# First attention: stored maxima laid under two more key tiles, and one tile of values issued earlier

### What does this kernel compute?

```python
heads, dim_head = (16, 64)
q = ln_lat @ Wq                      # 2 x 1024 queries
kv = jnp.concatenate([xn, ln_lat], axis=1) @ Wkv   # 77 + 1024 keys and values
k, v = jnp.split(kv, 2, axis=-1)
weight = jnp.einsum('bhld,bhnd->bhln', q * scale, k * scale)
weight = jnp.where(full_mask[:, None, None, :], weight, neg)
weight = jax.nn.softmax(weight, axis=-1)
out = jnp.einsum('bhln,bhnd->bhld', weight, v)
x = x + out.transpose(0, 2, 1, 3).reshape(b, l, heads * dim_head) @ Wout
```

### What was edited?

Tiles 6 and 7 join the tiles under which ScalarE lays the maxima: tile 6 is laid after the exponential of tile 4, tile 7 after that of tile 5. As before, the first lay after an exponential waits until that exponential is complete. For these tiles TensorE leaves out the fourth product and waits for the lay. The values of tile 3 are issued before the scores of tile 7 and no longer after the last `max` jobs.

```diff
-LAY_AFTER = {3: (4, 5), 6: (8,)}
+LAY_AFTER = {3: (4, 5), 4: (6,), 5: (7,), 6: (8,)}
 LAID = tuple(t for after in LAY_AFTER.values() for t in after)
...
-    second = [("inv", 0), ("cmax", 0), ("cmax", 1), s[4], *m[8:10], s[5], *m[10:12], *k[1], s[6], *m[12:14], s[7], *m[14:16], *v[3:7]]
+    second = [("inv", 0), ("cmax", 0), ("cmax", 1), s[4], *m[8:10], s[5], *m[10:12], *k[1], s[6], *m[12:14], v[3], s[7], *m[14:16], *v[4:7]]
```

### What does the profiler show before the change?

One profiled execution on the slowest core, in us unless ns is written; L12 is line 12 of the kernel. 1 busy time (PEld: TensorE's weight loads), 2 busy tenths in 40 slices (PEclk: granted clock), 3 DMA queues, 4 the chain that ended last, 5 costly groups with the idle time before them and its releaser, 6 DMA issues. The chain is left out here.

```text
span 1498.3 us, 22308 instructions
## 1 busy us (share of the span) xinstructions
PE 1301.3 (87%) x8410; PEld 800.2 (53%) x8421; DVE 1008.0 (67%) x1794; ACT 784.7 (52%) x1019; POOL 718.5 (48%) x326
## 2 busy tenths in 40 slices
PE   5959999999999999999999999979999667679118
PEld 4735555555555555555555555537666545468018
DVE  6256677676677677677566666674687599466984
ACT  5225555555555555555455555546455545448753
POOL 3406767766766767767766667652100234101000
PEclk9979999999999999999999999999999789999559
DMA  5440000000000000000000000004000100000001
GB/s 209 178 131 1 16 17 1 16 17 1 16 16 1 16 16 1 16 16 1 16 16 1 16 16 1 1 25 165 1 1 1 35 1 2 1 0 0 0 0 57
DMA packets 38171, 39.15 MB, mean 26 GB/s; under 512 B 2606, under 2 KB 34714, under 8 KB 38068
## 3 DMA queue, kind: packets, MB, share of 16 engines
q1 hardware_dynamic: 38068, 37.75, 7.6%
HBM read 26.49 MB, written 11.12 MB: 25 GB/s over the span
## 5 line engine op out<-in xcount | busy, mean ns | idle before, releaser
L625 POOL TENSOR_TENSOR att_acc<-att_acc,att_probs 128x1024 f32<-128x1024 f32 (+1 forms) x224 | 541.1, 2415 | 80.5 <-ACT att_probs L681 46.0
L753 DVE TENSOR_REDUCE att_mx<-att_side 128x1 f32<-128x512 f32 x528 | 339.6, 685 | 57.2 <-PE att_side L871 50.8
L681 ACT ACTIVATE att_probs<-att_sc 128x1024 f32<-128x1024 f32 x256 | 262.2, 1025 | 117.5 <-PE att_sc L927 113.4
L939 PE MATMUL att_po<-att_probs,att_v 128*64 128x512 f32 (+1 forms) x1152 | 268.4, 601 | 0.0
L620 POOL TENSOR_TENSOR att_acc<-att_probs 128x1024 f32<-128x1024 f32 x32 | 76.4, 2388 | 216.8 <-ACT att_probs L681 216.8
L939 PEld LDWEIGHTS att_po<-att_probs,att_v 128*64 128x64 f32 (+1 forms) x1152 | 74.2, 136 | 134.9 <-issue 119.2
L871 PE MATMUL att_side<-att_kh,att_qh 64*128 64x512 f32 x528 | 126.5, 465 | 17.1 <-DVE att_mx L753 12.6
L779 DVE SCALAR_TENSOR_TENSOR res_x<-att_side,att_o_inv,res_x 128x256 f32<-128x256 f32 x264 | 115.6, 479 | 30.9 <-PE att_side L910 20.6
L927 PE MATMUL att_sc<-att_qh,att_kh 64*128 64x512 f32 (+1 forms) x576 | 128.2, 430 | 1.0 <-ACT att_probs L681 1.0
L927 PE MATMUL att_sc<-att_qh,att_kl 64*128 64x512 f32 (+1 forms) x576 | 117.8, 394 | 0.0
L927 PE MATMUL att_sc<-att_ql,att_kh 64*128 64x512 f32 (+1 forms) x576 | 116.6, 390 | 0.0
(11 more groups left out here) (325 smaller groups left out, 2605.9 us busy)
## 6 DMA issues: line engine op xcount, KB each, us to landing
v_scratch<-val_vs SPq DMA_DIRECT2D x16, 512.0 KB
att_v<-v_scratch SPq DMA_DIRECT2D x16, 512.0 KB
moe_raw<-w_upT SPq DMA_DIRECT2D x2, 1408.0 KB, 10.0
res_x<-x SPq DMA_DIRECT2D x4, 512.0 KB, 5.9
moe_raw<-w_downT SPq DMA_DIRECT2D x2, 1024.0 KB, 6.3
out<-res_x SPq DMA_DIRECT2D x4, 512.0 KB, 3.1
att_qm<-att_maxrow SPq DMA_DIRECT2D x66, 2.0 KB
wv_raw<-L_xattn_Wkv SPq DMA_DIRECT2D x1, 1024.0 KB
```

The source lines that it names most:

```text
L625: nc.gpsimd.tensor_tensor(a[0:rows, :, :], a[0:rows, :, :], slot[0:rows, :, :], ALU.add).then_inc(acc_done, 1)
L681: nc.scalar.activation(dst, src, ACT.Exp).then_inc(exp_done, 1)
L753: nc.vector.tensor_reduce(mx[:, 4 * head + tile, half:half + 1], bank[:, :], AX.X, ALU.max).then_inc(side_done, 1)
L939: last = pe.matmul(po[rows_of[h], :], v[j // 2][0:rows, t, rows_of[h]], pr[0:rows, h, :], start=(t == 0), stop=(t == NKT - 1), skip_group_ ...
```

### How fast was the old version?

| | |
|---|---|
| time, median of 3 runs (lowest to highest) | 1500.11 us (1498.15 to 1503.22) |
| profiled execution: its time, its span | 1500.07 us, 1498.3 us |
| TensorE busy | 1301.3 us (87%) |
| VectorE busy | 1008.0 us (67%) |
| ScalarE busy | 784.7 us (52%) |
| GpSimd busy | 718.5 us (48%) |
| 100 to 950 us (inside the first attention), TensorE busy | 824.85 of 850 us |
| the same stretch, ScalarE busy | 464.43 of 850 us |
| the same stretch, granted clock | 1.00 |

### What did the forecast say?

It took TensorE to bound the first attention, with VectorE's reductions partly setting the pace in the changed section. Odd units lose and even units gain, 16 x 0.24 - 16 x 0.16 = +1.3 us, giving 1501.4 us, range 1494 to 1509.

### Did it help?

The edit hardly moved the run time (+0.2%).

| | before | after |
|---|---|---|
| time, median of 20 runs (lowest to highest), us | 1501.14 (1498.15 to 1506.64) | 1504.01 (1502.22 to 1506.09) |
| ratio, 95% interval | | 1.002 (1.0013 to 1.0026) |
| span of the profiled execution, us | 1498.3 | 1502.6 |

A forecast was written before the change was run, and what follows sets the result against it.

The forecast's parts named there:

- within 0.3%: Whole kernel: the time stays within 0.3% of before, chance 0.50, against faster 0.22 and slower 0.28.
- the account of the even units: Even j: ScalarE's high part of k comes later, but tile 3's values are done by then; about 0.16 us gained.
- the wrong lay of the two: Odd j: tile 7's scores wait for their lay, starting at 709.55 instead of 709.1; about 0.24 us lost per unit.
- the split run of values: Each unit: moving tile 3's values makes two runs of value products; the second costs about 0.35 us.
- The rival that all but a third of 14.6 us is kept: Attention: the split costs little and lays come in time; about 1490 us; chance of faster 0.22.
- the end of the sum: First attention, 32 units: 16 x 0.24 lost less 16 x 0.16 gained gives +1.3 us.

### Why was the prediction right, and where the rest of the slowdown lies?

The forecast was 1501.4 us, 1.3 us more than before, with "within 0.3%" as the likeliest case. Measured were 2.9 us more (ratio 1.002). The direction of its sum was right, and so was the account of the even units; in the odd units it laid the loss on the wrong lay of the two and still came near their length; the size of the whole was half of what came.

- **The main cause.** The change takes two TensorE products from each of 32 units (0.23 us each, 14.6 us in all), and none of it reaches the end: the attention became 1.8 us longer. In the sixteen units with odd j a lay under tile 6 stands in ScalarE's order between the exponentials of tiles 4 and 5 and can begin only when the first is complete, so TensorE idles 0.50 us before the scores of tile 6. With the lay under tile 6 alone beside the moved values, odd units are 0.51 us longer than before; with the lay under tile 7 alone beside them, they are 0.07 us shorter. With both lays cut from 1.03 to 0.23 us and all else the same, the attention is 8.1 us shorter than in the changed kernel and 6.3 us shorter than before. So of the 14.6 us, 8.1 went to ScalarE's time, and the other 8.3 (14.6 less 6.3) to what is there without long lays: the split run of values and the pace of VectorE's reductions.
- **The split run of values.** The prediction took 0.35 us for one more run of value products in each unit. In the trace after, the max pair before the values of tile 3 takes 0.32 us to their start (a pair back to back takes 0.23), the four products take 1.01 us for 4 x 0.213 = 0.85, and the first score pair behind them 0.34 instead of 0.23: 0.09 + 0.16 + 0.11 = 0.36. The run without any new lay has the same 1.01 and 0.34 us, so no lay is waited for in them. That the sum agrees with the estimate is partly luck: it took 0.42 - 0.23 = 0.19 us for the entry, from a max pair that had just waited for VectorE, and after such a wait the pair is itself 0.1 us slower (0.42 to 0.43 us to the values with a wait before it, 0.32 without). With the move alone, 0.13 (even) and 0.17 us (odd) of the 0.36 reach the end of a unit, 4.8 us in all; the rest hides in waits for VectorE's reductions. The products of scores use the array as two halves of 64 rows, the products of values use all 128 rows. The Trainium skill, page "TensorEngine Tiling (Array Packing)", section "Key Properties", says "Mode switching requires drain", with no price; the gaps at both ends agree with it, though no run here separates such a drain from another cause of the gaps.
- **Odd units.** Forecast was +0.24 us for each, measured is +0.28. The prediction put the loss on the scores of tile 7 waiting for their lay, and had them start 709.55 us into the trace before; they start at 709.61 (711.07 - 1.46). But what holds them is the wait before the scores of tile 6, which it didn't name: those start 0.68 us later than before (708.93 - 1.46 = 707.47 against 706.79). The account of a unit is: two products fewer, -0.46; one more run of values, +0.36; the late scores of tile 6, +0.68; waits for VectorE, with the slower pairs after them, of about 0.3 us that are now filled. That is +0.28. The lay under tile 7 ends at 710.95 and the values of tile 3 end at about the same time, so the wait for it is hidden, and the same chain of two lays gave nearly the right start for the wrong reason. With the lay under tile 6 alone an odd unit is +0.51, which less the 0.23 of the product that tile 7 then still has is the same +0.28: the lay under tile 7 costs an odd unit nothing. With that lay alone it is 0.24 us shorter than with the move alone, which is the whole price of a product.
- **Even units.** Forecast was -0.16 us, measured -0.18, by the path that was forecast. There the k job (six products, 1.4 us) stands between the scores of tiles 5 and 6 and covers the lay under tile 6. The lay under tile 7 then stands before ScalarE's high part of k. The delay of that part was forecast at 0.79 us and measured at 0.74, of the reductions behind it 0.73 and 0.67, of the last max pair 0.75 and 0.66. Either lay alone beside the moved values brings an even unit to -0.10, 0.23 less than the move alone (+0.13): one lay is free there. Both together bring it to -0.18 instead of -0.33, and with short lays it is at -0.335, so the two together cost about 0.15.
- **The rival that all but a third of 14.6 us is kept** (about 1490 us) fell: even with lays of 0.23 us only 6.3 us are gained in the attention. The rest goes to the split run and to VectorE, whose eight reductions of 0.66 us set the pace of this section in odd units (in the run with short lays TensorE still waits for one before each of the max pairs behind tiles 5 and 6, 0.16 and 0.15 us).
- **The term that was mis-sized** is the end of the sum: it took nothing but the attention into account. 16 x 0.28 - 16 x 0.18 is 1.6 us, and the stretch in the traces gives 1.8; the median of the runs rose by 2.9. In the profiled executions the code behind the attention, which did not change, took 2.0 us more (502.2 against 500.2). More than half of it appears where the clock came back later, as the last section shows. The mean granted clock of every execution points to this as the rule for the changed kernel and not an accident of its trace: 0.947 to 0.951 in its twenty executions, against 0.952 or more in sixteen of eighteen executions of the kernel before. By an estimate, 6.8 us more at half the clock in a trace of 1502.6 us take 0.002 from the mean. The mean doesn't say where in the kernel the clock was low, and why the changed kernel meets the later return is open.

The stretch of the attention, and the code behind it, all from the traces in us. The forecast of the whole change was made from the trace before alone; the others were put down before each run, with the trace of the changed kernel known:

| kernel | attention, forecast | measured | code behind it |
|---|---|---|---|
| before | | 889.8 | 500.2 |
| whole change | +1.3 | +1.8 | 502.2 |
| values moved alone | +4.8 | +4.8 | 502.4 |
| lay under tile 7 alone, values moved | -2.7 | -2.5 | 499.8 |
| lay under tile 6 alone, values moved | +6.4 | +6.7 | 500.5 |
| both lays cut short, values moved | -6.2 | -6.3 | 502.9 |
| both lays, values not moved | +29 | +34.2 | 503.7 |

### What carries over to other kernels?

Taking work from the busiest engine by giving a copy to an idler one pays only where the copy ends before the busy engine comes to need it; look at the order of the second engine around each place, since its share of busy time (52% here) says nothing of that. A lay that must wait for the exponential before it made TensorE 0.68 us late where nothing else stood in between; with the moved values in between, or behind a job that takes 1.4 us, a lay of the same 1.03 us was free. Two copies that are each free need not be free together (0.15 us in the even units): try each alone. Filling a wait with a piece of a longer run has its own price (0.36 us here), so a filled wait should be longer than that.

### What did the runs show of the hardware that was not expected?

**Short waits can cost the clock.** With the lays alone, odd units have two waits of TensorE of 0.50 and 0.85 us, 2.1 us apart. Of the fifteen odd units whose length the trace gives, eleven took 27.05 us, with a granted clock of 1.00 in each. Four took 28.6 us, and in each of the four the mean granted clock was 0.94. Windows of one of the four (start:end, busy us of PE, PEld, DVE, ACT, POOL, then the granted clock, the DMA share and GB/s):

```profile
203.00:209.00 6.00, 5.86 (x38) 2.74 (x36) 4.79 (x8) 3.07 (x4) 5.04 (x3) 1.00 0.00 0
209.00:214.00 5.00, 3.65 (x20) 1.93 (x20) 3.04 (x6) 4.82 (x6) 4.71 (x3) 0.79 0.02 3
214.00:219.00 5.00, 5.00 (x23) 1.44 (x19) 2.26 (x4) 0.69 (x2) 4.37 (x2) 0.87 0.00 0
```

and its timeline on TensorE:

```profile
209.59 0.50 PE L927 MATMUL att_sc<-att_qh,att_kh 64*128 64x512 f32 x2 [0.50 <-ACT att_sc L689]
...
211.66 0.61 PE L927 MATMUL att_sc<-att_qh,att_kh 64*128 64x512 f32 x2 [0.85 <-ACT att_sc L689]
212.06 0.63 PE L927 MATMUL att_sc<-att_ql,att_kh 64*128 64x512 f32 x2
212.49 0.63 PE L927 MATMUL att_sc<-att_qh,att_kl 64*128 64x512 f32 x2
...
213.48 4.55 PE L939 MATMUL att_po<-att_probs,att_v 128*64 128x512 f32 x16
```

From 211.66 on a pair takes 0.43 us instead of 0.24, the lower of the clock's two levels (1.2 and 2.4 GHz), and the values 4.55 instead of 3.65 us. This unit is 1.6 us longer than its like; the four together make 6.2 us, and units of 27.05 us throughout would have made the attention 28 us longer (16 x 0.68 + 16 x 1.08), where 34.2 was measured. Why the same waits cost the clock in some units and not in others is open.

**The clock behind the attention.** The same code in the two traces, windows of 6, 3 and 12 us from 12 us after the last row sum on, before:

```profile
1010.07:1016.07 6.00, 3.88 (x17) 3.26 (x18) 5.03 (x13) 2.07 (x4) 2.85 (x2) 0.66 1.03 353
1016.07:1019.07 3.00, 3.00 (x14) 1.95 (x13) 2.57 (x11) 0.71 (x3) 0.00 (x0) 1.00 1.06 394
1019.07:1031.07 12.00, 12.00 (x62) 9.00 (x61) 6.06 (x18) 10.01 (x22) 5.22 (x4) 1.00 0.10 35
```

and after:

```profile
1012.44:1018.44 6.00, 3.83 (x16) 3.13 (x16) 5.61 (x14) 2.27 (x5) 2.77 (x2) 0.50 1.04 371
1018.44:1021.44 3.00, 2.93 (x7) 1.30 (x8) 2.59 (x10) 0.52 (x2) 0.00 (x0) 0.50 1.06 396
1021.44:1033.44 12.00, 12.00 (x61) 9.16 (x60) 6.21 (x18) 10.01 (x22) 5.26 (x4) 0.98 0.10 37
```

Both kernels come out of an idle stretch of TensorE of 7.8 us; before, the full clock was back within the first window, after only in the third (the low clock lasts 10.2 us before and 17.1 us after in the records of the two traces), with 7 matmuls in the second window instead of 14. One product there (the first of L1424) starts 19.3 us behind the last row sum before and 20.6 us after, 1.3 us of the 2.0. The kernels with the values moved alone and with the short lays show the late return too, and with the lay under tile 7 it is early. So the stretch behind the attention varies from trace to trace by over 2 us, as much as the change is worth. It varies within one kernel too: of the ten executions with the lay under tile 7 alone and the values moved, the five with a mean granted clock of 0.954 or 0.955 took 1497.6 to 1498.5 us, and the five with 0.947 to 0.951 took 1499.7 to 1503.0 us. The length of the attention, whose units (but for the first) repeat to about 0.1 us within a trace while the clock holds, tells small changes apart that the whole time does not.
